# Bilinear blending of gathered corners: x products on ScalarE, x sums in two wide VectorE additions

### Which function is being tuned?

```python
off = offset.reshape(b, 9, 2, h, w)
px = xx + off[:, :, 0]
py = yy + off[:, :, 1]
# _grid_sample_taps: x0, y0 = floor; wx1, wy1 = the fractions
out = v00 * ((1 - wx1) * (1 - wy1) * m00)[:, None] + v10 * (wx1 * (1 - wy1) * m10)[:, None] \
    + v01 * ((1 - wx1) * wy1 * m01)[:, None] + v11 * (wx1 * wy1 * m11)[:, None]
y_def = jnp.einsum('bcthw,oct->bohw', sampled, def_w.reshape(c, c, 9))
```

### Which lines change?

ScalarE gets a new piece of work at the head of each tick, with no lag: it waits for the gather of third n and multiplies the two x difference vectors of each of the 3 taps by the x fraction, in place (3 operations of 192 elements). VectorE waits for that and adds for all three taps at once: one addition of 3 x 96 elements into the gather buffer (the upper edge), one of 3 x 96 into PSUM (the y difference). Its three operations along y are kept, and now read the y difference from PSUM.

```diff
+        mixed = sums[:, QUART * W:QUART * W + THIRD * C]
...
+            def weigh(sa, n):
+                t, th = divmod(n, 3)
+                k = sa.slot(N_TH, n, RING)
+                wait(act, s_got[k], (sa.use(N_TH, n, RING) + 1) * (16 * THIRD))
+                for a in range(THIRD):
+                    step = gbuf[:, k, 4 * a + 2:4 * a + 4, :].rearrange("p a c -> p (a c)")
+                    ins = act.activation(step, step, ACT.Copy, scale=wts[:, sa.par, t, THIRD * th + a, 0:1])
+                ins.then_inc(s_part, 1)
...
             def iteration(new, old, at, sa, last):
                 for tick in range(TICKS):
+                    if sa is not None:
+                        weigh(sa, tick)
                     im, n = sampling(tick, LAG_PE, sa, last)
                     if im is not None:
                         samples(im, n)
...
                 if axis == 0:
-                    wait(dve, s_got[k], (sa.use(N_TH, n, RING) + 1) * (16 * THIRD))
-                else:
-
-                    dve.wait_ge(s_mid, sa.at(N_TH, n + 1))
+
+                    dve.wait_ge(s_part, sa.at(N_TH, n + 1))
+                    wait(dve, s_mul, sa.at(N_TH, n))
+                    cell = gbuf[:, k, :, :].rearrange("p (t a) c -> p t a c", a=4)
+                    dve.tensor_tensor(cell[:, :, 0, :], cell[:, :, 0, :], cell[:, :, 2, :], ALU.add)
+                    dve.tensor_tensor(mixed.rearrange("p (t c) -> p t c", t=THIRD), cell[:, :, 1, :], cell[:, :, 3, :],
+                                      ALU.add).then_inc(s_mid, 1)
+                    return
+
+                dve.wait_ge(s_mid, sa.at(N_TH, n + 1))
                 for a in range(THIRD):
-                    to, step = (gbuf[:, k, 4 * a + x:4 * a + x + 2 - axis, :].rearrange("p a c -> p (a c)") for x in (0, 2 - axis))
-                    ins = dve.scalar_tensor_tensor(out=to, in0=step, scalar=wts[:, sa.par, t, THIRD * th + a, axis:axis + 1],
-                                                   in1=to, op0=ALU.mult, op1=ALU.add)
-                ins.then_inc(s_mul if axis else s_mid, 1)
+                    ins = dve.scalar_tensor_tensor(out=gbuf[:, k, 4 * a, :], in0=mixed[:, a * C:(a + 1) * C],
+                                                   scalar=wts[:, sa.par, t, THIRD * th + a, 1:2],
+                                                   in1=gbuf[:, k, 4 * a, :], op0=ALU.mult, op1=ALU.add)
+                ins.then_inc(s_mul, 1)
```

More of the change, by code:

```diff
@@ L442, in build @@
         s_vturn = sem("s_vturn")
+        s_part = sem("s_part")
         s_mid = sem("s_mid")
```

### What did one profiled run look like?

How to read it: one execution, slowest core, us unless ns; L and a number is a source line. 1 busy time by engine, 2 the same in 40 slices (tenths; PEclk the granted TensorE clock), 3 DMA queues, 4 the chain that set the end, 5 groups by cost and what they waited for, 6 DMA issues and landing times.

```text
span 12137.6 us, 203216 instructions
## 1 busy us (share of the span) xinstructions
PE 9986.3 (82%) x60102; PEld 7932.5 (65%) x60102; DVE 10388.2 (86%) x23311; ACT 5376.2 (44%) x10441; POOL 8078.1 (67%) x7204
## 2 busy tenths in 40 slices
PE   5888988888888888888888888888888888888730
PEld 2677766667766666777666677666767766677630
DVE  7798898988889888888988888898888899987542
ACT  3444444444445444444544444444444444443212
POOL 0277777767777777777777677677767767777740
PEclk7798888888888888888888888878888887888755
DMA  0255555545555554555555455555455555545569
GB/s 20 73 157 159 159 154 160 152 142 155 161 157 154 158 151 145 156 160 157 155 158 152 143 154 161 154 152 159 145 149 156 159 150 156 160 141 164 173 193 295
DMA packets 642168, 1869.76 MB, mean 154 GB/s; under 512 B 148071, under 2 KB 258159, under 8 KB 622582
## 3 DMA queue, kind: packets, MB, share of 16 engines
q0 software_dynamic: 460800, 1416.04, 40.1%
q1 hardware_dynamic: 180220, 439.85, 11.8%
HBM read 1573.36 MB, written 280.77 MB: 153 GB/s over the span
## 4 chain that ended last, share of the span: by engine, by line
PE 44%; DVE 28%; issue 13%; ACT 6%; DMA 5%; POOL 2%; SPq 0%; DVEq 0%; ACTq 0%; POOLq 0%
PE bank L807 16%; DVE gbuf L1304 12%; PE bank L830 8%; DVE sums L1172 8%; PE bank L665 6%; PE bank L822 4%; POOL gbuf L617 2%; DMA xb<-x_scratch 2%; DMA corner_scratch<-cort 2%; PE bank L731 2%; PE bank L654 2%; PE bank L652 2%; PE bank L797 1%; PE bank L714 1%; PE bank L695 1%
## 5 line engine op out<-in xcount | busy, mean ns | idle before, releaser
L617 POOL DMA_INDIRECT gbuf<-corner_scratch,rowi x7200 | 8077.9, 1122 | 3648.6 <-issue 2022.2
L1304 DVE SCALAR_TENSOR_TENSOR gbuf<-gbuf,wts 128x192 f32<-128x192 f32 (+1 forms) x14400 | 4411.9, 361 | 454.4 <-DMA gbuf<-corner_scratch,rowi 403.5
L1172 DVE SCALAR_TENSOR_TENSOR sums<-hbuf,wdw,sums 128x784 f32<-128x784 f32 x3072 | 3172.9, 1033 | 27.8
L830 PE MATMUL bank<-wd,samp 97*128 97x96 f32 x14400 | 2229.0, 323 | 80.8 <-DVE zt L1312 79.9
L830 PEld LDWEIGHTS bank<-wd,samp 97*128 97x128 f32 x14400 | 2166.4, 239 | 128.7 <-DVE zt L1312 110.9
L807 PE MATMUL bank<-wc,aux 102*128 102x164 f32 x14400 | 2227.2, 311 | 19.5 <-DMA aux<-freq_scratch 19.5
L807 PEld LDWEIGHTS bank<-wc,aux 102*128 102x128 f32 x14400 | 2104.8, 196 | 137.5 <-issue 80.0
L1054 ACT ACTIVATE samp<-bank 96x384 f32<-96x384 f32 x2400 | 1161.3, 484 | 2131.1 <-PE bank L822 2114.7
L822 PE MATMUL bank<-ident,gbuf 128*96 128x128 f32 x7200 | 1445.6, 318 | 758.0 <-ACT zc L1065 400.2
L822 PEld LDWEIGHTS bank<-ident,gbuf 128*96 128x96 f32 x7200 | 941.4, 146 | 1164.8 <-issue 625.1
L665 PE MATMUL bank<-dwo,w2t 128*96 128x392 f32 (+1 forms) x2560 | 1011.6, 536 | 145.3 <-ACT hbuf L900 119.0
(11 more groups left out here) (149 smaller groups left out, 10230.4 us busy)
## 6 DMA issues: line engine op xcount, KB each, us to landing
corner_scratch<-cort SPq DMA_DIRECT2D x416, 384.0 KB
gbuf<-corner_scratch,rowi POOLq DMA_INDIRECT x7200
gbuf<-z_scratch SPq DMA_DIRECT2D x32, 1200.0 KB, 12.7
xb<-in_x SPq DMA_DIRECT2D x32, 1176.0 KB, 7.6
x_scratch<-xb SPq DMA_DIRECT2D x32, 1176.0 KB, 7.0
abuf<-sa_scratch SPq DMA_DIRECT2D x32, 1176.0 KB
xb<-x_scratch SPq DMA_DIRECT2D x32, 1176.0 KB, 16.3
out<-dwo SPq DMA_DIRECT2D x32, 1176.0 KB, 8.1
```

The costliest lines, as they stand in the source:

```text
L617: pool.indirect_dma_start(out=gbuf[:, k, 4 * a:4 * a + 4, :].rearrange("p a c -> p (a c)"), out_offset=None, in_=corner_d[sa.par], in_offs ...
L830: mm = pe.matmul(y_bank[:, 0:C], samp[:, k, tap, :], wd[:, tap, :], start=(tap == 0), stop=(tap == TAPS - 1))
L1172: dve.scalar_tensor_tensor(out=ends if tap == TAPS1 - 1 else acc, in0=hb[:, dy:dy + QUART, dx:dx + W], scalar=wdw[:, k, tap + 1:tap + 2], ...
L1304: ins = dve.scalar_tensor_tensor(out=to, in0=step, scalar=wts[:, sa.par, t, THIRD * th + a, axis:axis + 1], in1=to, op0=ALU.mult, op1=ALU.add)
```

### What were the times without the change?

| quantity | before |
|---|---|
| median of 3 runs | 12126.52 us |
| profiled execution, its own time | 12140.27 us |
| span in the profile | 12137.6 us |
| VectorE busy | 10388.2 us (86%), 23311 instructions |
| TensorE busy, matmul | 9986.3 us (82%) |
| GpSimd busy | 8078.1 us (67%), 7200 gathers |
| ScalarE busy | 5376.2 us (44%), 10441 instructions |
| chain that ended last | TensorE 44%, VectorE 28%, issue 13%, ScalarE 6%, DMA 5%, GpSimd 2% |
| of it, the blending operations on VectorE (L1304) | 12% |
| VectorE at L1304 idle for gathers to land | 403.5 us |
| mean granted TensorE clock | 0.814 of full speed |

### What did the forecast say?

The prediction saw no single engine as the bound, with VectorE and GpSimd both full in the 50 us from 5900; 120 us won against 215 us lost made the kernel slower, 12220 us, range 11900 to 12600.

### Faster or slower?

The edit cost 2.7% of the run time.

| | before | after |
|---|---|---|
| median | 12123.86 us (12113.5 to 12154.34, 4 runs) | 12467.03 us (12450.51 to 12483.52, 4 runs) |
| ratio | | 1.0271, 95% interval 1.0252 to 1.0289 |
| span in the profile | 12137.6 us | 12464.6 us |
| VectorE busy | 10388.2 us | 9841.8 us |
| ScalarE busy | 5376.2 us | 7725.9 us |

The account below looks back on a forecast made before the run.

Parts of the forecast that it names:

- 120 us won: VectorE's blending: two additions of 288 elements replace three operations; its share of the last-ending chain saves about 120 us.
- 215 us lost: TensorE stalls from late gathers and lost slack: 4.7 us plus 2 us per image, 6.7 x 32 = 215 us.
- full together: In the 50 us from 5900, VectorE is busy 49.79 us and GpSimd 40.55 us with small gaps, both full.
- 12% of the chain that ended last: Blending's share of that chain; 0.15 of 1.84 us of it is saved, about 120 us.
- The prediction's way to the other side: Gathers land in time, ScalarE works in idle time, VectorE saves 240 us: 11890 us; chance of faster by over 0.3% 0.37.
- The size of the operations: VectorE's additions of 288 elements take 0.46 us each; ScalarE's multiplications of 192 about 335 ns, 1.0 us per tick.
- The step that failed: Much of ScalarE's 2400 us of new work fits into its 2114.7 us of waiting at the eviction of samples.
- 2 us per image: TensorE stalls in the dense stretches, where eleven thirds bring ScalarE from 33.17 to about 44 of 50 us busy.
- The prediction's largest loss: ScalarE waits for gather n at the tick's head, ahead of every eviction; late gathers cost some 4.7 us per image.

### Why the size of the prediction was wrong

**The direction.** The prediction said slower, by about 96 us; the kernel became slower by 343 us (12123.86 to 12467.03 us). Both terms of its sum were too small, the loss by more: 120 us won and 215 us lost were forecast, and 269 us won and about 607 us lost were measured (489 us for ScalarE's work and 118 us for the new waits).

**The main cause.** The time of ScalarE's new multiplications, 1.13 us per tick, and most of all in the stage of the second FFT and of the corner table. There TensorE and ScalarE take turns over two PSUM banks, and while ScalarE multiplies, TensorE's results wait for their eviction. With multiplications of a constant that nobody reads and that wait for no other engine, the kernel took 12348.56 us; with none it took 11859.48 us: 489 us for the work alone. With the same work in only 24 of 75 ticks, those of that stage, it took 12237.9 us, 378 us more than with none. In the changed kernel the stage went from 108.9 to 119.3 us per image (means), 333 us over 32 images, while ScalarE's busy share of a stretch of it rose from 55% (59.91 of 109 us) to 68% (81.93 of 120 us).

**The form in which it costs.** More than half of the loss is TensorE running longer, and not TensorE waiting. In that stretch TensorE was busy 91.08 of 109 us before and 100.54 of 120 us after: 9.46 of the 11 us are busy time, 1.54 us idle time, and the granted clock fell from 0.79 to 0.73. The idle time says less than it seems to there, since TensorE also waits less for VectorE than before (4.4 us ahead of its transposes of the gathered thirds, and 0.4 us after). Between the kernel with nothing on ScalarE and the one with the dummy work in that stage, only ScalarE's work differs: 8.72 of 13 us are busy time, 4.28 us idle time, and the clock fell from 0.79 to 0.73 as well. So ScalarE's work brought the lower clock with it. Over the whole span the dummy work in every tick lengthened the profiled execution by 488 us (11868.4 to 12356.2 us), of which TensorE was busy 269.5 us. The prediction had no term for the clock.

**What bounds the kernel.** The prediction took VectorE and GpSimd to be full together, and so gave VectorE's saving only by its 12% of the chain that ended last, 120 us. With the two wide additions and nothing on ScalarE the kernel took 11859.48 us against 12128.17 us before: the saving was worth 269 us, of some 402 us that VectorE's blending was less busy (4411.9 to 4009.5 us). GpSimd did not hold this back, but the run does not show that it was not full before: its 7200 gathers kept their number and each became shorter, a mean of 1060 ns in that run after 1122 ns before, so part of the 269 us may be GpSimd's. The prediction's way to the other side, VectorE's saving at its full worth in the two thirds of the time in which it is full, put that at 240 us, which is near; its other half, that ScalarE's work fits into idle time, did not come. The term was mis-sized: 120 us forecast, 269 us measured.

**The size of the operations.** This step held for VectorE: two additions of 288 elements were estimated at 0.46 us each and took 455 and 458 ns. For ScalarE 335 ns per multiplication were estimated; the mean of one is 448 ns, though three in a row take 1.13 us against the estimated 1.0 us. The Trainium skill, "ScalarE: Activation LUTs", rules for kernel authors, budgets about 0.3 us per instruction that takes one operand through a pointer (there the bias, here the scale) and about 0.83 ns per element; by that figure one of 192 elements is estimated at 0.46 us. The trace agrees, with a mean of 448 ns for one.

**The step that failed.** The prediction counted ScalarE's 2400 us of new work as mostly absorbed by the 2114.7 us in which ScalarE waited ahead of the eviction of samples, and left 2 us per image, 64 us in all, for the dense stretches. The work alone cost 489 us. Part of the step is true: that idle time fell to 659.1 us, and in the convolution stage the work cost nothing (134.4 us per image with none, 134.5 us with it). But idle time summed over the span is of use only in the stage where it lies. In the stage of the second FFT the work cost 10.9 us per image (106.2 to 117.1 us), and in that of the first FFT 4.1 us. ScalarE never became the busiest engine of the stage of the second FFT, and its work still cost time, because it stood in a chain with TensorE.

The Trainium skill says in "Perfetto Trace Analysis", optimization strategy, that kernels sometimes have several regimes in which the most contended engine changes over time. The trace agrees: before the change VectorE was the busiest in a stretch of the second FFT (105.97 of 109 us) and TensorE in one of the convolution (121.78 of 137 us).

**The wait at the head.** The prediction's largest loss, one tick of 4.7 us per image or 150 us, was to come from ScalarE waiting for the gather ahead of every eviction. With that wait and the signal to VectorE kept, and the multiplications left out, the kernel took 11923.95 us, only 64 us more than with neither. The changed kernel, with the work and these waits both, took 12467.03 us, so that beside the work the waits cost 118 us (12467.03 - 12348.56). The forecast was thus somewhat too large, and its reason did not come: gathers did not land late, as ScalarE idled 440.4 us for them where VectorE had idled 403.5 us before. Whether the head of the tick is a bad place for the work itself no run shows: with the dummy work at the end of ScalarE's tick the kernel took 12358.11 us against 12348.56 us, but the end of one tick is followed at once by the head of the next, and the order of ScalarE's instructions was the same.

**The wait that the profile shows first.** After the change VectorE idles 1535.8 us for ScalarE. It is a consequence for the most part. Without the multiplications 1117.5 us of such waiting remained and the kernel was faster than before the change; with VectorE's blending one tick later the wait fell to 401.7 us and the kernel took 12508.55 us, no less, while TensorE's transposes waited 85 us more for VectorE (66.9 to 152.1 us).

**What stays open.** TensorE's busy time over the span rose from 9986.3 to 10179.6 us for the same 60102 matmuls. That is an account of TensorE's time and not a test of the clock, and the ends of matmuls are modelled in the profile. No run held the clock still, so what the loss would be at an unchanged clock is not known. Nor does a run show what in ScalarE's work made the clock fall. The dummy work was tried in all ticks and in those of the second FFT, but not in those of another stage alone, and the two banks were not made three.

### What carries over to other kernels?

Before moving work to an engine that is idle for half of the span, look at its busy share and its place in each stage: where it takes turns with another engine over one or two PSUM banks, time given to it can come through in their chain even at 55% busy. Here about 26 us of it per image cost 12.5 us, in part as a lower granted clock of TensorE, so read the length of the matmuls too and not only the waits. A large new wait in the profile after a change is not yet its price; here 1117.5 us of it cost 64 us. Move the work and the dependence one at a time: dummy work that nobody reads, and a signal without work, each against a run with neither, told the cause. And in a program that runs tick after tick, the end of a tick and the head of the next are one place; to test the place of a piece of work, put it between two others.

### What did the runs show of the hardware?

GpSimd's gathers became shorter when VectorE's blending changed. The 7200 indirect DMA instructions had a mean of 1122 ns before, 1060 ns with the two wide additions and nothing else changed, and 1048 ns in the full change:

```profile
L619 POOL DMA_INDIRECT gbuf<-corner_scratch,rowi x7200 | 7549.1, 1048 | 4494.8 <-PE bank L824 2024.0 <-issue 1984.9 <-DVE rowi L1293 485.9
```

The Trainium skill, "GPSIMD Engine Reference", specifications, says that GpSimd shares its SBUF interfaces with VectorE and contends with VectorE's instructions that have two SBUF inputs. Before the change all six blending operations of a tick read two tensors in SBUF; after it the three along y take one input from PSUM, and only the two additions still read two, 0.92 us per tick together where the six operations took 1.84 us. The rows fit this, but no run tried the PSUM operand alone, so the reason stays open.

The operand in PSUM cost VectorE nothing here: an operation of 96 elements along y had a mean of 308 ns with it, against 311 ns with both inputs in SBUF before.
